# Maxima split with one subtraction and transposed jointly, and GpSimd taking both tiles of a shared norm

### What is the reference?

```python
def layer(x, ...):                     # three times, with 16 heads of 8 dimensions
    h = layernorm(x) * (1 + scale1) + shift1
    q, k, v = heads(h @ Wq), heads(h @ Wk), heads(h @ Wv)   # rotated in layers 2 and 3
    attn = softmax(einsum("bhqd,bhkd->bhqk", q, k) * s, axis=-1)
    x = x + gate1 * (merge(attn @ v) @ Wo)
    h = layernorm(x) * (1 + scale2) + shift2
    return x + gate2 * (gelu(h @ W1) @ W2)
# last layer: two masked MLPs on one norm, added, then a feed-forward MLP on another norm
```

### Which lines change?

The maxima of a group are kept as f32 words whose upper bf16 half is taken as it stands; one subtraction writes the remainder, as bf16, beside it. The constant rows in `k_stack` become -1 in place of 1. `mx` has three sets in place of two, and `MAX` waits for the transposition of the group three before. The two tiles are transposed at once: a 16x128 result in place of 8x256, one ScalarE copy of it, and two DMAs of 2 KB in place of one of 4 KB. In a shared norm GpSimd normalises both tiles; before, VectorE did the first and GpSimd the second.

```diff
@@ -53,6 +53,7 @@
 MAX_BANKS = 3
 EXP_BANKS = 4
 RING_P = 16
+MAX_SETS = 3

@@ -272,8 +273,8 @@
 NORM_NO = {item[1:]: n for item, n in number_items("ST", "SX").items()}
 SCALED = {}
 for _item in number_items("XH"):
-    SCALED[_item[1:]] = max(SCALED.values(), default=0) + (1 if shared(_item[1:]) else len(tiles_of(_item[2])))
-SHARED_NO = {norm: n for n, norm in enumerate(norm for norm in SCALED if shared(norm))}
+    SCALED[_item[1:]] = max(SCALED.values(), default=0) + (0 if shared(_item[1:]) else len(tiles_of(_item[2])))
+SHARED_NO = {norm: TH * n for n, norm in enumerate(norm for norm in SCALED if shared(norm))}
 COS_NO = {item: n for n, item in enumerate(i for i in number_items("K", "Q") if i[1] >= NB)}
 ROPED_NO = number_items("RK", "RQ")
 SPLIT_K_NO = {item[1:3]: n for n, item in enumerate(i for i in number_items("K", "RK") if i[0] == "RK" or i[1] < NB)}
@@ -412,9 +413,9 @@
         var_eps = sb("var_eps", [P, 4, T])
         rstd = sb("rstd", [P, 4, T])
         half = sb("half", [P, 5])
-        mx = sb("mx", [P, 2, 2, TH, HALVES, 2, 2])
-        ones_rows = sb("ones_rows", [4, S], BF16)
-        mrows = sb("mrows", [8, 2, HALF], BF16)
+        mx = sb("mx", [P, MAX_SETS, TH, HALVES, 2, 2])
+        minus_rows = sb("minus_rows", [4, S], BF16)
+        mrows = sb("mrows", [16, 2, P], BF16)
         ang, turns = hid_12[:, 0:2], hid_12[:, 2]

         def xhat(slot, t):
@@ -581,7 +582,9 @@
                     hc, g = G // GROUPS, G % GROUPS
                     b = (hc // 2) % NB
                     sp.wait_ge(*read_by_act(item))
-                    sp.dma_start(q_stack[MAX_SLOTS, b, 2 * g:2 * g + 2, cols_of(hc % 2)], mrows[:, G % 2, :]).then_inc(rows_in_stack[G % 2], 16)
+                    for t in range(TH):
+                        tile = TH * (hc % 2) + t
+                        sp.dma_start(q_stack[MAX_SLOTS, b, 2 * g:2 * g + 2, tile * P:(tile + 1) * P], mrows[8 * t:8 * t + 8, G % 2, :]).then_inc(rows_in_stack[G % 2], 16)
                     background(G)
                 if name == "ZQ":
                     sp.wait_ge(*read_by_act(("EXP", 2 * (k - NB) + 1, HALF_BEATS - 1, 1)))
@@ -590,7 +593,7 @@
                     if k < NB and c == 0:
                         sp.wait_ge(k_zero[k], 1)
                         sp.wait_ge(ones_tile_set, 1)
-                        sp.dma_start(k_stack[MAX_SLOTS, k], ones_rows[:, :].unsqueeze(1).to_broadcast([4, PAIRS, S])).then_inc(ones_set[k], 16)
+                        sp.dma_start(k_stack[MAX_SLOTS, k], minus_rows[:, :].unsqueeze(1).to_broadcast([4, PAIRS, S])).then_inc(ones_set[k], 16)
                     stack(k, 0, c, k_stack, PARTS_K, split_k, SPLIT_K_NO, stacked_k)
                 if name == "DQ":
                     if c == 0 and k == 1:
@@ -711,7 +714,7 @@
                     take_exp(n)
                     for j, t in enumerate(tiles):
                         if shared(item[1:]):
-                            pe.wait_ge(*((xhat_ready, SCALED[item[1:]]) if j == 0 else (xhat_pool, SHARED_NO[item[1:]] + 1)))
+                            pe.wait_ge(xhat_pool, SHARED_NO[item[1:]] + j + 1)
                         else:
                             pe.wait_ge(xhat_ready, SCALED[item[1:]] - len(tiles) + j + 1)
                         mm = pe.transpose(exp_bank(n)[:, j * P:(j + 1) * P], xhat(slot, t), ident[:, :])
@@ -805,7 +808,7 @@
                     hc, n, j = k, h, c
                     G = GROUPS * hc + n // GROUP_BEATS
                     if n % GROUP_BEATS == 0 and j == 0:
-                        pe.wait_ge(rows_in_stack[G % 2], 16 * (G // 2 + 1))
+                        pe.wait_ge(rows_in_stack[G % 2], 16 * TH * (G // 2 + 1))
                     score_for_exp(hc, n, j, 0)
                     score_for_exp(hc, n, j, 1).then_inc(exp_full, 1)
                 elif name == "MAX":
@@ -828,11 +831,8 @@
                     n = EXP_USE[item]
                     pe.wait_ge(max_split, G + 1)
                     take_exp(n)
-                    out = exp_bank(n).bitcast(BF16)
-                    for t in range(TH):
-                        both_parts = mx[:, G % 2, 1, t].rearrange("p j part a -> p (j part a)").bitcast(BF16)[:, 1::2]
-                        mm = pe.transpose(out[0:8, t * P:(t + 1) * P], both_parts, ident_bf[:, :])
-                    mm.then_inc(exp_full, 1)
+                    upper_halves = mx[:, G % MAX_SETS].rearrange("p t j part a -> p (t j part a)").bitcast(BF16)[:, 1::2]
+                    pe.transpose(exp_bank(n).bitcast(BF16)[0:16, 0:P], upper_halves, ident_bf[:, :]).then_inc(exp_full, 1)
                 elif name == "PV":

                     i = k
@@ -982,8 +982,8 @@
                     G, n = k, EXP_USE[item]
                     act.wait_ge(exp_full, n + 1)
                     if G >= 2:
-                        act.wait_ge(rows_in_stack[G % 2], 16 * (G // 2))
-                    act.activation(mrows[:, G % 2, :], exp_bank(n)[0:8].bitcast(BF16)[:, 0:HALF], ACT.Copy).then_inc(exp_read, 1)
+                        act.wait_ge(rows_in_stack[G % 2], 16 * TH * (G // 2))
+                    act.activation(mrows[:, G % 2, :], exp_bank(n)[0:16].bitcast(BF16)[:, 0:P], ACT.Copy).then_inc(exp_read, 1)
                 else:
                     dense(item)

@@ -1063,12 +1063,12 @@
                     statistics(b, item[1:])
                 elif name == "SX":
                     statistics(b, item[1:])
-                elif name == "XH":
+                elif name == "XH" and not shared(item[1:]):
                     slot = SLOT[item[1:]]
                     dve.wait_ge(rstd_ready, NORM_NO[item[1:]] + 1)
                     for norm in TWO_BEFORE[item[1:]]:
                         dve.wait_ge(*read_by_act(("TR",) + norm))
-                    for t in tiles[:1] if shared(item[1:]) else tiles:
+                    for t in tiles:
                         dve.tensor_scalar(xhat(slot, t), x[:, b, t, :], mv[:, slot, t, 0:1], rstd[:, slot, t:t + 1],
                                           ALU.subtract, ALU.mult).then_inc(xhat_ready, 1)
                 elif name == "XG0":
@@ -1120,10 +1120,10 @@
                         dve.wait_ge(max_read, FULL[n])

             dve.memset(warm[:, :].bitcast(F32), 0.0).then_inc(first_tile_set, 1)
-            dve.memset(mx[:, :, :, :, :, :, :], 0.0)
+            dve.memset(mx[:, :, :, :, :, :], 0.0)
             dve.memset(half[:, 4:5], 0.0).then_inc(zeros_set, 1)
             dve.memset(half[:, 0:T], -0.5).then_inc(id_ready, 1)
-            dve.memset(ones_rows[:, :], 1.0).then_inc(ones_tile_set, 1)
+            dve.memset(minus_rows[:, :], -1.0).then_inc(ones_tile_set, 1)
             dve.memset(v_ones[:, 0], 0.0).then_inc(v_set[0], 1)
             dve.wait_ge(v_set[0], 1)
             set_ones(dve, 0)
@@ -1133,22 +1133,18 @@
                 if name == "SPLIT":

                     G = k
-                    upper = mx[:, G % 2, 1].rearrange("p t j part a -> p (t j) (part a)").bitcast(BF16)[:, :, 1::2]
-                    for j in range(HALVES):
-                        dve.wait_ge(*read_by_dve(("MAX", G // GROUPS, GROUP_BEATS * (G % GROUPS) + GROUP_BEATS - 1, j)))
-                    if G >= 2:
-                        dve.wait_ge(*read_by_act(("ROWS", G - 2, 0, 0)))
-                    settle(dve.tensor_reduce(upper[:, :, 2:4], mx[:, G % 2, 0, :, :, 1].rearrange("p t j a -> p (t j) a").unsqueeze(3), AX_X, ALU.max, negate=True))
-                    dve.tensor_reduce(mx[:, G % 2, 1, :, :, 0].rearrange("p t j a -> p (t j) a"), mx[:, G % 2, :, :, :, 1].rearrange("p both t j a -> p (t j) a both"),
-                                      AX_X, ALU.add, negate=True).then_inc(max_split, 1)
+                    dve.wait_ge(max_read, max(FULL[MAX_USE["MAX", G // GROUPS, GROUP_BEATS * (G % GROUPS) + GROUP_BEATS - 1, j]] for j in range(HALVES)))
+                    words = mx[:, G % MAX_SETS].rearrange("p t j part a -> p (t j) part a")
+                    halves = words.bitcast(BF16)
+                    dve.tensor_tensor(halves[:, :, 1, 1::2], words[:, :, 0], halves[:, :, 0, 1::2], ALU.subtract).then_inc(max_split, 1)
                 elif name == "MAX":
                     hc, m, j = k, h, c
                     G, n = GROUPS * hc + m // GROUP_BEATS, MAX_USE[item]
                     pair, t = max_pair_of(m)
-                    if G >= 2 and m % GROUP_BEATS == 0:
-                        dve.wait_ge(max_split, G - 1)
+                    if G >= MAX_SETS and m % GROUP_BEATS == 0 and n == min(MAX_USE["MAX", hc, m, jj] for jj in range(HALVES)):
+                        dve.wait_ge(*read_by_act(("ROWS", G - MAX_SETS, 0, 0)))
                     dve.wait_ge(max_full, FULL[n])
-                    dve.tensor_reduce(mx[:, G % 2, 0, t, j, 1, pair % 2:pair % 2 + 1], max_bank(n), AX_X, ALU.max).then_inc(max_read, 1)
+                    dve.tensor_reduce(mx[:, G % MAX_SETS, t, j, 0, pair % 2:pair % 2 + 1], max_bank(n), AX_X, ALU.max).then_inc(max_read, 1)
                 else:
```

(8 more changed lines are left out.)

### What does the profiler show before the change?

The page is one execution under the profiler, slowest core; times in us unless marked ns, Lnnn a source line. Parts: engine busy times, 40 slices in busy tenths (PEclk is TensorE's granted clock), DMA queues, the critical chain, the costliest instruction groups (busy, mean ns, idle before and its releaser), DMA issues.

```text
span 369.9 us, 10416 instructions
## 1 busy us (share of the span) xinstructions
PE 359.4 (97%) x3703; PEld 204.8 (55%) x3704; DVE 323.8 (88%) x769; ACT 315.3 (85%) x632; POOL 186.8 (51%) x290
## 2 busy tenths in 40 slices
PE   8999999999999999999999999999999999999996
PEld 3635444446655555655457555565554564557875
DVE  6389999999999799898999999998999999973672
ACT  6304888999999899889999899999899999998874
POOL 5385899953595143771034792216780102023873
PEclk9989999999999999999999999999999999999999
DMA  7810427310015000014000033000041000000001
GB/s 244 224 41 18 119 82 193 102 45 17 6 31 144 3 2 6 2 45 132 4 0 3 3 90 86 4 2 7 1 133 43 2 4 4 2 4 2 1 3 57
DMA packets 17187, 17.64 MB, mean 48 GB/s; under 512 B 2460, under 2 KB 15454, under 8 KB 17120
## 3 DMA queue, kind: packets, MB, share of 16 engines
q1 hardware_dynamic: 15840, 16.19, 15.7%
q10 hardware_dynamic: 1296, 0.79, 0.9%
HBM read 6.62 MB, written 0.52 MB: 19 GB/s over the span
## 4 chain that ended last, share of the span: by engine, by line
PE 43%; POOL 3%; ACT 2%; issue 1%; DVE 1%; POOLq 0%; ACTq 0%
PE pv_ps L849 14%; PE max_ps L662 7%; PE exp_ps L671 7%; PE max_ps L795 4%; PE exp_ps L782 4%; PE exp_ps L717 1%; PE exp_ps L631 1%; POOL rstd L1171 1%; PE max_ps L631 1%; ACT probs L974 1%; PE exp_ps L834 1%; PE max_ps L652 1%; PE max_ps L753 1%; ACT hid L950 1%; PE exp_ps L760 0%
## 5 line engine op out<-in xcount | busy, mean ns | idle before, releaser
L1151 DVE TENSOR_REDUCE mx<-max_ps 128x1 f32<-128x512 f32 x384 | 240.9, 681 | 7.8 <-PE max_ps L662 6.3
L974 ACT ACTIVATE probs<-exp_ps 128x512 f32<-128x512 f32 x384 | 200.2, 604 | 15.9 <-PE exp_ps L671 14.6
L662 PE MATMUL max_ps<-k_stack,q_stack 64*128 64x512 bf16 x384 | 111.3, 384 | 2.6 <-issue 2.0
L849 PE MATMUL pv_ps<-probs,v_ones 128*32 128x256 f32 x1536 | 103.2, 385 | 0.1
L671 PE MATMUL exp_ps<-q_stack,k_stack 64*128 64x256 bf16 x768 | 98.4, 272 | 1.1 <-DMA q_stack<-mrows 1.1
L1170 POOL TENSOR_SCALAR var_eps<-mv 128x2 f32<-128x2 f32 (+2 forms) x33 | 6.4, 193 | 138.2 <-DVE mv L1008 137.2
L849 PEld LDWEIGHTS pv_ps<-probs,v_ones 128*32 128x32 f32 x1536 | 43.0, 109 | 31.9 <-issue 8.8
L671 PEld LDWEIGHTS exp_ps<-q_stack,k_stack 64*128 64x128 bf16 x768 | 41.9, 94 | 29.5 <-ACT probs L974 13.3
L662 PEld LDWEIGHTS max_ps<-k_stack,q_stack 64*128 64x128 bf16 x384 | 31.9, 93 | 46.2 <-DVE mx L1151 27.2
L782 PE MATMUL exp_ps<-hT,w 128*128 128x256 f32 x96 | 26.7, 397 | 0.1
L1171 POOL TENSOR_TENSOR rstd<-var_eps,half 128x2 f32<-128x2 f32 (+2 forms) x33 | 23.5, 713 | 2.7
(11 more groups left out here) (129 smaller groups left out, 480.9 us busy)
## 6 DMA issues: line engine op xcount, KB each, us to landing
k_stack<-parts SPq DMA_DIRECT2D x36, 128.0 KB, 2.7
q_stack<-parts SPq DMA_DIRECT2D x30, 128.0 KB
w<-in_w_dram SPq DMA_DIRECT2D x4, 448.0 KB, 3.7
w<-in_w_dram SPq DMA_DIRECT2D x4, 256.0 KB, 2.9
w<-in_ada_dram SPq DMA_DIRECT2D x1, 896.0 KB, 5.0
w<-in_rows_dram SPq DMA_DIRECT2D x1, 832.0 KB, 6.8
q_stack<-mrows SPq DMA_DIRECT2D x48, 4.0 KB
x<-in_x_dram SPq DMA_DIRECT2D x2, 256.0 KB, 3.4
```

The lines of the kernel that those rows point to most:

```text
L662: return pe.matmul(max_bank(n), half(q_stack, b, pair, j)[:, t * P:(t + 1) * P], half(k_stack, b, pair, j), start=True, stop=True)
L849: mm = pe.matmul(pv_ps[32 * j:32 * j + 32, cols_of(g // 2)], v_ones[:, b, kt, 4 * g + j, :], probs[:, (4 * i + j) % RING_P, cols_of(of_two ...
L974: act.activation(probs[:, tile % RING_P, :], exp_bank(e), ACT.Exp, scale=SCORE_SCALE[hc // 2 // NB]).then_inc(exp_read, 1)
L1151: dve.tensor_reduce(mx[:, G % 2, 0, t, j, 1, pair % 2:pair % 2 + 1], max_bank(n), AX_X, ALU.max).then_inc(max_read, 1)
```

### What were the times without the change?

| what | value |
|---|---|
| time, median of 3 (lowest to highest) | 373.02 us (370.99 to 373.16) |
| span of the profiled execution | 369.9 us |
| PE busy | 359.4 us (97%) |
| DVE busy | 323.8 us (88%) |
| ACT busy | 315.3 us (85%) |
| POOL busy | 186.8 us (51%) |
| row maxima on DVE, 384 of 128x512 | 240.9 us, mean 681 ns |
| exponentials on ACT, 384 of 128x512 | 200.2 us, mean 604 ns |
| ACT copy of 8x256 to `mrows`, 48 of them | 17.2 us, median 357 ns |
| DMAs from `mrows`, 48 of 4 KB | 625 ns each on the queue's engine |

### What did the forecast say?

The prediction took DVE to pace attention, with PE and ACT also near their limit. It summed 373.0 - 6 + 2.5 = 369.5 us, leaned to 368.5 as banks come free earlier, and gave a range of 363.5 to 373.5 us.

### Did it help?

Change in run time: +3.6%.

The change made the kernel slower: 385.9 us median (383.64 to 387.59, four executions) against 372.39 us (370.99 to 373.16), a ratio of 1.0363 with a 95% interval of 1.0307 to 1.0418. The profiled execution took 383.64 us, with a span of 381.7 us against 369.9.

A forecast was written before the change was run, and what follows sets the result against it.

The forecast's parts named there:

- Between attention work this hides: Shared norms: GpSimd's added 822 ns before a norm's second transpose was claimed to be hidden behind attention.
- only 2 us for the end of the kernel: Last 25 us: less work to hide behind, so three waits for GpSimd's added work were charged, 2 us.
- strongest counter-case: At 25 norms, fixed-order TensorE waits half of 822 ns: 10 us lost, 377 us; slower by over 1% had chance 0.14.
- A third of DVE's relief counts as time: Attention: of 17 us taken off DVE by split and norms, a third was counted as gained, 6 us.
- The second DMA "mostly hidden", 0.5 us: Maxima's rows: the second DMA lands later by up to one issue of 0.6 us, mostly hidden; 0.5 us charged.
- Half the transpositions and half the columns of ScalarE's copies: Maxima: PE loses 48 small transposes and ACT half its copies' columns, some 0.1 us less each.
- DVE is what paces attention: Attention: PE's weight loads wait 27.2 us for DVE to free a bank of scores, so DVE sets the pace.

The follow-up runs named there:

- the subtraction alone: Kernel before with only the one subtraction, the rows of -1 and three sets of maxima; transposes, DMA and norms as before: 373.58 us, ratio 1.0077.

### Why was the prediction wrong?

The change was forecast to give some 4 us and cost 13.5. The main cause is the move of the norms to GpSimd: with that alone the kernel took 378.95 us against 370.98, 8.0 us more, since two tiles that two engines had made side by side now come one after the other, and TensorE, which works in fixed order, stands still for them. The work on the maxima alone cost 5.6 us (376.62), and here the second DMA lengthened another wait of TensorE, the one for the maxima's rows at each group of heads; together the two make 13.6. The engine time saved was small: VectorE's busy time fell by 6.2 us (323.8 to 317.6), where the forecast took 17 off it. The 5.6 us are in part the opening's: counted from the first transposition of maxima on, in profiled executions, the norms alone cost 7.8 us, the work on the maxima alone 3.3 and the whole change 12.0.

- **"Between attention work this hides", and only 2 us for the end of the kernel.** This is the step that failed most. The forecast let GpSimd's second tile of 0.8 us vanish behind attention in all norms but three. With GpSimd doing its tile twice and VectorE its own as before, so that the second tile and all behind it on GpSimd are 0.8 us late and nobody is relieved, the kernel took 382.88 us against 371.9, 11.0 us more. Its profiled execution was 12.8 us longer, 8.1 of them in attention (309.7 us against 301.6) and 4.6 in the end. Some norms had no slack at all: at one norm inside attention VectorE and GpSimd had worked side by side and TensorE was served after 0.7 us; with the norms alone moved, TensorE stood 0.94 us for the first tile and 0.39 us for the second, and ScalarE and VectorE then stood behind it. The forecast named this as its strongest counter-case, 10 us for half of 822 ns in each of 25 norms, and gave it too small a chance.
- **A third of DVE's relief counts as time.** For the norms the share is not refuted: the relief was worth some 3.0 us, the difference between the 11.0 us of lateness without relief and the 8.0 us of the norms moved, but the intervals of the two (8.8 to 13.1 and 6.6 to 9.3 us) leave it uncertain. What failed is the size of the relief. The norms were put at 8.7 us less work on VectorE, and with them alone its busy time fell by 6.2. For the split, the one instruction that stays was put at the cost of an old one, 8.4 us saved in all. With the subtraction alone the split took 13.8 us against 16.2, 288 ns in the mean, as a subtraction with two inputs in SBUF was held up to over 200 ns beside GpSimd instructions in 12 of 48 cases; and VectorE's busy time did not fall at all (324.2 us against 323.8). Attention took 301.8 us against 301.6: nothing was gained there.
- **The second DMA "mostly hidden", 0.5 us.** With the DMA of the rows cut in two, and nothing else, the kernel took 380.15 us against 370.98, 9.2 us more. In the profiled executions, 9.4 us apart, 3.1 us of this lie in the opening, before the first of these DMAs, at a lower clock of TensorE; the 6.3 us behind that are what the two DMAs can have cost. One more DMA of 2 KB per group that nobody waits for cost 3.7 us (375.58 against 371.9), 2.1 of them behind the opening. The rest is that the rows land later: TensorE's weight loads and matmuls waited 11.4 and 6.0 us for them in place of 3.6 and 1.1. The forecast took the one issue of 0.6 us as the bound of the loss per group but set almost all 48 of them to nothing; 6.3 us over 48 groups are 0.13 us each.
- **Half the transpositions and half the columns of ScalarE's copies.** The copy fell from 357 to 249 ns, as forecast, and 48 transpositions went. This was not run by itself. If the parts add up, it gave back some 4 us: from the first transposition on, the subtraction alone cost 0.9 us and the two DMAs alone 6.3, and the whole work on the maxima 3.3. (By the medians, which carry the uneven opening as well, it would be 6.2.) It shortens the very way of the rows that the DMA lengthens: with all the work on the maxima TensorE waited 7.6 and 2.2 us for the rows, with the two DMAs alone 11.4 and 6.0.
- **"DVE is what paces attention."** The longest wait of TensorE's weight loads pointed there, but with VectorE 6.2 us less busy the wait for it rose from 27.2 to 30.8 us. Three engines were nearly full, joined by waits of a fixed order. That the ways between them set the pace, more than the busy time of one, fits the experiments; no run sped up VectorE by itself to test it.

What stays open: the subtraction alone was 2.6 us slower, with nothing lost in attention. Its profiled execution was behind by 3.0 us at the first transposition, in a stretch where TensorE had a lower clock (below), but its seven executions at a mean clock of 0.995 or more took 372.21 to 374.34 us, above most of the 369.49 to 372.73 of the kernel before. Whether the subtraction, the third set of maxima or the order of waits does that was not separated. Why the opening of some kernels ran longer at the lower clock, with no changed instruction ahead of it but constants, is open too.

### What carries over to other kernels?

Where engines run a fixed common order, first follow each changed value from its producer to the engine that waits for it, and count the added delay there in full unless the trace shows slack at that place. Freed busy time on an engine that was 88% busy was worth perhaps a third here, and less of it came free than the instruction times promised. Two engines that each do half of a short step side by side give its shortest delay, and giving all of it to the slower one saves work but adds delay. A small DMA is no free extra: one more per group on the same queue cost some 2 us when nobody waited for it and some 6 us when the data that were waited for came in two parts, so a narrower transposition that needs two DMAs in place of one has to win more than that, and here did not. Before a loss is shared out among the parts of a change, look where in the execution it lies: a part of it may stand ahead of anything that was changed.

### What did the hardware show that was not expected?

An instruction of VectorE with 8 elements per partition took up to 1158 ns when it had two inputs in SBUF and ran beside one of GpSimd; most took 160 to 186 ns, some of these while GpSimd ran as well.

TensorE's clock fell at a place where it had stood. In the changed kernel it did nothing from 230.4 to 232.0 us, and then:
```profile
232.01 0.37 PE L665 MATMUL max_ps<-k_stack,q_stack 64*128 64x512 bf16 x1 [1.62 <-issue]
...
234.85 0.60 PE L665 MATMUL max_ps<-k_stack,q_stack 64*128 64x512 bf16 x1
```
The same product of 512 columns takes 0.37 us at the full clock, 2.4 GHz, and 0.60 us less than 3 us later, at the lower level, 1.2 GHz (the granted clock of the microsecond from 233 is 0.60 in the mean, and of the two behind it 0.50). In the forty slices of the page before only one, in the opening, shows a fall; after, a second one shows in the slice around 234 us. Two of the four executions of the changed kernel had a mean clock of 0.991 and took 383.64 and 384.7 us, two had 0.982 and took 387.1 and 387.59. The opening differs too: from 12 to 60 us the mean clock was 0.96 before, 0.93 with the maxima alone and 0.89 with the subtraction or the two DMAs alone, and in these the first transposition came 2.0 to 3.1 us later. For the norms the clock is not the main cause of the loss: with the norms alone one execution ran at a mean clock of 1.0 and still took 379.0 us, where five of the kernel before at that clock took 369.49 to 372.06.
